# Routing of a token mixture of experts inside the attention's bodies, deeper block loads, spread gathers, and a causal mask on TensorE

## What was changed

Both causal layers have their bodies written out instead of a loop (the outer phase keeps its loop). In layer 0 the body of batch i also takes the statistics of batch i-1 and routes batch i-2: GpSimd normalises (VectorE did), TensorE transposes, gates and ranks into the two spare banks, VectorE does the gate in ten pieces between its maxima, and GpSimd scatters four sets of rows in that body and four in the next. Only the last batch is left for behind the layer. The blocks' row loads have three slots and stand three ahead of the store; GpSimd issues the weight loads. The gathers have two buffers and are spread over eight steps of a layer 1 body. The first pass's mask is a second matmul into the same bank (identity times a triangle of -1e30, bf16, 128 columns), and `maxima` is a plain reduction.

```diff
+        XSLOT = 3
+        blk_x = [q_parts[:, n, :].bitcast(F32) for n in range(XSLOT)]
...
+        fetched = [w1_sb[:, 2 * n:2 * n + 2, :].rearrange("p n (c d) -> p (n c) d", c=TC) for n in range(2)]
+        route_xn = [w1_sb[:, 4 + n, :].rearrange("p (c d) -> p c d", c=TC) for n in range(2)]
...
+            if ph is not outer:
+                for b in range(NB + 1):
+                    body(n + b, b % 2, b > 0, b < NB, b < NB - 1)
+                return
             body(n, 0, False, True, True)
             with eng.Fori(0, (NB - 4) // 2) as j:
                 body(j * 2 + (n + 1), 1, True, True, True)
@@ -357,6 +365,10 @@
             body(n + NB - 2, 0, True, True, True)
             body(n + NB - 1, 1, True, True, False)
             body(n + NB, 0, True, False, False)
+
+        def routed_at(ph, i, ago):
+
+            return ph is layer[0] and i >= ago
...
             def fill_block(j):
-                e = sp.value_load(blk_expert[0:1, j:j + 1], min_val=0, max_val=E - 1)
-                wait(sp, tok["hidden"], (j - WSLOT + 1) * FC)
-                sp.dma_start(blk_w1[j % WSLOT], e_w1[0, bass.ds(e, 1), :, :].rearrange("o d f -> (o d) f"))\
-                    .then_inc(w1_loaded[j % WSLOT], 16)
-                r = sp.value_load(blk_row[0:1, j:j + 1], min_val=0, max_val=ROWS - BLK)
+                r = row_of[j] = sp.value_load(blk_row[0:1, j:j + 1], min_val=0, max_val=ROWS - BLK)
                 if j == 0:
                     sp.wait_ge(x_rows_out[0], FILLED + SCATTERED)
                     sp.wait_ge(x_rows_out[1], SCATTERED)
-                wait(sp, tok["blk_T"], j - 1)
-                sp.dma_start(blk_x[j % 2].rearrange("p (s d) -> p s d", s=2),
-                             routed[bass.ds(r, BLK), :].rearrange("(p s) d -> p s d", s=2)).then_inc(x_loaded[j % 2], 16)
+                wait(sp, tok["blk_T"], j - XSLOT + 1)
+                sp.dma_start(blk_x[j % XSLOT].rearrange("p (s d) -> p s d", s=2),
+                             routed[bass.ds(r, BLK), :].rearrange("(p s) d -> p s d", s=2)).then_inc(x_loaded[j % XSLOT], 16)
 
             def store_block(j):
-                r = sp.value_load(blk_row[0:1, j:j + 1], min_val=0, max_val=ROWS - BLK)
                 sp.wait_ge(tok["y_ready"], j + 1)
-                sp.dma_start(routed[bass.ds(r, BLK), :].rearrange("(p s) d -> p s d", s=2),
+                sp.dma_start(routed[bass.ds(row_of[j], BLK), :].rearrange("(p s) d -> p s d", s=2),
                              blk_y[j % 2].rearrange("p (s d) -> p s d", s=2)).then_inc(y_rows_out[j % 2], 16)
 
-            fill_block(0)
-            fill_block(1)
+            for j in range(XSLOT):
+                fill_block(j)
             for j in range(NBLK):
-                if j + 2 < NBLK:
-                    fill_block(j + 2)
+                if j + XSLOT < NBLK:
+                    fill_block(j + XSLOT)
                 store_block(j)
...
+            def fetch(b, par, m):
+
+                if m == 0:
+                    wait(pool, tok["place_now"], b + 1)
+                    wait(pool, tok["finished"], b - 1)
+                pool.indirect_dma_start(out=fetched[par][:, m, :], out_offset=None, in_=routed[:, :],
+                                        in_offset=bass.IndirectOffsetOnAxis(ap=place_now[par][:, m:m + 1], axis=0))\
+                    .then_inc(rows_fetched[par], 16)
+
+            def route_rstd(b):
+
+                pool.wait_ge(tok["stats_done"], R0 + b + 1)
+                pool.tensor_scalar(var_eps2[:, :], mean_var2[:, :, 1], EPS, None, ALU.add).then_inc(tok["rstd_chain"], 1)
+                pool.wait_ge(tok["rstd_chain"], b * 3 + 1)
+                pool.tensor_tensor(rstd2[:, :], var_eps2[:, :], minus_half[:, 0:TC], ALU.pow).then_inc(tok["rstd_chain"], 1)
+
+            def route_normalise(b, piece):
+
+                t = route_xn[b % 2]
+                if piece == 0:
+                    wait(pool, x_rows_out[b % 2], b // 2 * (16 * 2 * TC) + (0 if b % 2 else FILLED) if b > 1 else 0)
+                    wait(pool, tok["xT_ready"], R0 + b - 1 if b > 1 else 0)
+                    pool.tensor_tensor(t, tokens(yr, b), mean_var2[:, :, 0:1].to_broadcast([P, TC, P]), ALU.subtract)\
+                        .then_inc(tok["rstd_chain"], 1)
+                else:
+                    pool.wait_ge(tok["rstd_chain"], b * 3 + 3)
+                    pool.tensor_tensor(t, t, rstd2[:, :].unsqueeze(2).to_broadcast([P, TC, P]), ALU.mult)\
+                        .then_inc(tok["xn_ready"], 1)
+
+            def route_before(b):
+
+                pool.wait_ge(tok["chosen"], b + 1)
+                wait(pool, tok["rank_ready"], b)
+                n = b * (TC + 1)
+                pool.tensor_copy(before[:, 0, :], before[:, TC, :]).then_inc(tok["before_chain"], 1)
+                for c in range(TC):
+                    pool.wait_ge(tok["before_chain"], n + c + 1)
+                    pool.tensor_tensor(before[:, c + 1, :], before[:, c, :], chosen[:, c, :], ALU.add)\
+                        .then_inc(tok["before_chain"], 1)
+
+            def route_gap(b):
+                pool.wait_ge(tok["gap_ready"], b + 1)
+                pool.tensor_tensor(gap_exp[:, :], e_const[:, :], gap[:, :], ALU.pow).then_inc(tok["gap_exp"], 1)
+
+            def route_scatter(b, n):
+
+                c, m = n // 2, n % 2
+                if n == 0:
+                    if b == 0:
+                        pool.wait_ge(x_rows_out[0], FILLED)
+                    pool.wait_ge(tok["place_ready"], b + 1)
+                    pool.wait_ge(tok["xn_ready"], R0 + b + 1)
+                pool.indirect_dma_start(out=routed[:, :], in_=route_xn[b % 2][:, c, :], in_offset=None,
+                                        out_offset=bass.IndirectOffsetOnAxis(ap=place_all[:, b * TC + c, m:m + 1], axis=0))\
+                    .then_inc(x_rows_out[b % 2], 16)
+
+            FETCH_STEPS = (0, 1, 2, 9, 10, 11, 14, 15)
+            SCATTER_STEPS = (12, 13, 14, 15)
+            SCATTER_STEPS_NEXT = (0, 2, 10, 11)
...
-                                fetch(i + (3 - NB))
+                            if ph is layer[1] and k in FETCH_STEPS and cur and not (isinstance(i, int) and i >= 2 * NB - 3):
+                                fetch(i + (3 - NB), 1 - q, FETCH_STEPS.index(k))
+                            if routed_at(ph, i, 2):
+                                if k < 2:
+                                    route_normalise(i - 2, k)
+                                if k == 9:
+                                    route_before(i - 2)
+                                    route_gap(i - 2)
+                                if k in SCATTER_STEPS:
+                                    route_scatter(i - 2, SCATTER_STEPS.index(k))
+                            if routed_at(ph, i, 3) and k in SCATTER_STEPS_NEXT:
+                                route_scatter(i - 3, SCATTER_STEPS_NEXT.index(k) + 4)
...
+            for n in range(4, 2 * TC):
+                route_scatter(NB - 2, n)
+            route_before(NB - 1)
+            route_gap(NB - 1)
+            for n in range(2 * TC):
+                route_scatter(NB - 1, n)
+
+            pool.wait_ge(tok["table_ready"], 2)
+            for j in range(NBLK):
+                e = pool.value_load(blk_expert[0:1, j:j + 1], min_val=0, max_val=E - 1)
+                wait(pool, tok["hidden"], (j - WSLOT + 1) * FC)
+                pool.dma_start(blk_w1[j % WSLOT], e_w1[0, bass.ds(e, 1), :, :].rearrange("o d f -> (o d) f"))\
+                    .then_inc(w1_loaded[j % WSLOT], 16)
             for n in range(2):
                 pool.wait_ge(y_rows_out[n], 16 * ((NBLK + 1 - n) // 2))
-            fetch(0)
-            fetch(1)
-            fetch(2)
+            for b in range(3):
+                for m in range(2 * TC):
+                    fetch(b, b % 2, m)
...
+            def route_stats(b):
+                dve.wait_ge(layer[0].s["residual_done"], b + 1)
+                wait(dve, tok["xn_ready"], R0 + b)
+                for piece in range(TC + 1):
+                    statistics(piece, yr, b, stats2, mean_var2, tok["mv_chain"], tok["stats_done"], R0 + b)
...
+            def route_gate(b, piece):
+                w = weight_all[:, b * TC:(b + 1) * TC, :]
+                if piece == 0:
+                    dve.wait_ge(tok["logits_ready"], b + 1)
+                    dve.tensor_tensor(logits[:, :, :], MB[:, 0:TC * E].rearrange("p (c e) -> p c e", c=TC),
+                                      gate_bias[:, 0, :].unsqueeze(1).to_broadcast([P, TC, E]), ALU.add)\
+                        .then_inc(tok["logits_copied"], 1)
...
+            GATE_PIECES = {(8, 0): 0, (8, 1): 1, (8, 2): 2, (8, 3): 3, (9, 0): 4, (10, 0): 5, (10, 1): 6, (10, 2): 7,
+                           (10, 3): 8, (11, 0): 9}
...
-                    if ph.causal:
-
-                        dve.sem_inc(s_own_dve, 1)
```

(153 more changed lines are left out.)

175 lines of the change are left out of this document (38 added, 137 removed).

## The program it belongs to

```
for l in range(2):
    x = x + attn(ln(x, ln1_w[l], ln1_b[l]), ...)         # causal, 16 heads
    h = ln(x, ln2_w[l], ln2_b[l])
    moe = token_moe if l == 0 else seq_moe
    x = x + moe(h, ...)

def combine_weights(logits):                              # logits = h @ gate_w + gate_b
    vals, idx = top_k(logits, 2)
    w = softmax(vals)                                     # two weights for each token
    return scatter of w to the 8 experts

out = sum over experts e of (gelu(h @ w1[e] + b1[e]) @ w2[e] + b2[e]) * cw[..., e]
```

## Baseline

| | before |
|---|---|
| median of 3 runs | 2126.47 us (2125.37 to 2133.65) |
| profiled execution: time, span | 2135.64 us, 2134.0 us |
| outer attention, 0 to 520 us | TensorE busy 462.86 us |
| layer 0 attention, 520 to 945 us | VectorE busy 315.12 us, ScalarE 251.55, GpSimd 175.48 |
| routing, 945 to about 1090 us | GpSimd busy 84.94 us of 155 up to 1100 |
| blocks, about 1090 to 1474 us | 39 blocks, one each 10.15 us |
| gathers before layer 1, 1476 to 1515 us | 24 of 0.95 us, 0.30 us apart |
| layer 1 attention, 1552 to 1978 us | TensorE busy 357.39 us, VectorE 327.94 |
| sequence experts, 1978 to 2134 us | TensorE busy 122.83 us |
| one routing scatter on GpSimd | 0.96 us, and 0.30 us to the next |

### Profiler output for the unedited kernel

The page is one execution under the profiler, slowest core; times in us unless marked ns, Lnnn a source line. Parts: engine busy times, 40 slices in busy tenths (PEclk is TensorE's granted clock), DMA queues, the critical chain, the costliest instruction groups (busy, mean ns, idle before and its releaser), DMA issues.

```text
span 2134.0 us, 37286 instructions
## 1 busy us (share of the span) xinstructions
PE 1604.9 (75%) x9686; PEld 854.5 (40%) x9799; DVE 1174.9 (55%) x4024; ACT 958.4 (45%) x2082; POOL 685.9 (32%) x823
## 2 busy tenths in 40 slices
PE   4999899998798999942246666664178888998597
PEld 1233333333344444421135555554024434444375
DVE  3888788885687888823310000000077778985333
ACT  1466666667366666620022222221035555666332
POOL 5122222231444554235520000001545555442122
PEclk9899999999799999965566666676579999999798
DMA  4633333333222234000011111111333333220231
GB/s 111 169 81 80 88 87 87 93 100 85 60 62 62 61 76 91 17 20 27 26 58 52 56 51 50 50 54 44 78 70 71 71 71 70 61 61 2 57 108 53
DMA packets 95003, 142.53 MB, mean 67 GB/s; under 512 B 15351, under 2 KB 79054, under 8 KB 89934
## 3 DMA queue, kind: packets, MB, share of 16 engines
q1 hardware_dynamic: 89662, 112.27, 22.6%
q0 software_dynamic: 5152, 28.19, 3.9%
HBM read 90.44 MB, written 66.85 MB: 74 GB/s over the span
## 4 chain that ended last, share of the span: by engine, by line
PE 28%; issue 8%; POOL 7%; DMA 5%; DVE 4%; SPq 3%; ACT 1%; DVEq 0%; another core or an unknown queue 0%; ACTq 0%; POOLq 0%
PE bank L1788 7%; DMA work<-routed_rows_dram 4%; PE bank L1650 3%; PE bank L1635 3%; PE bank L1624 3%; POOL routed_rows_dram L843 3%; PE bank L1729 3%; PE bank L1736 3%; POOL w_sb L670 2%; PE bank L1803 1%; PE bank L1779 1%; PE bank L1591 1%; PE bank L1540 1%; SPq L543 1%; SPq L541 1%
## 5 line engine op out<-in xcount | busy, mean ns | idle before, releaser
L940 ACT ACTIVATE work<-bank 128x512 f32<-128x512 f32 (+3 forms) x1536 | 677.1, 492 | 458.8 <-PE bank L1635 368.9
L1624 PE MATMUL bank<-stacks 112*128 112x512 bf16 (+3 forms) x1536 | 506.0, 343 | 99.4 <-DVE row_max L1217 40.5
L1217 DVE CUSTOM_DVE_ANT_0 bank<-bank,mask_q 128x512 f32<-128x512 f32 (+3 forms) x1024 | 480.6, 510 | 117.4 <-PE bank L1624 72.2
L1635 PE MATMUL bank<-stacks 128*128 128x512 bf16 (+3 forms) x1423 | 455.8, 334 | 21.8 <-ACT work L940 12.9
L1220 DVE TENSOR_REDUCE row_max<-bank 128x1 f32<-128x512 f32 x512 | 326.5, 682 | 76.2 <-PE bank L1624 73.8
L1650 PE MATMUL bank<-work,Vt 128*32 128x512 f32 (+3 forms) x3072 | 333.2, 506 | 32.8 <-POOL work L727 26.3
L1635 PEld LDWEIGHTS bank<-stacks 128*128 128x128 bf16 x1536 | 154.0, 102 | 405.4 <-ACT work L940 306.5
L727 POOL TENSOR_SCALAR_AFFINE_SELECT work<-work 128x512 f32<-128x512 f32 x256 | 163.5, 640 | 394.5 <-ACT work L940 394.0
L1624 PEld LDWEIGHTS bank<-stacks 112*128 112x128 bf16 x1536 | 152.9, 100 | 185.2 <-DVE row_max L1217 71.2
L1429 DVE TENSOR_TENSOR work<-bank,qk_f 128x256 f32<-128x256 f32 x39 | 16.6, 425 | 377.9 <-PE bank L1788 377.9
L670 POOL DMA_INDIRECT w_sb<-routed_rows_dram,place_now x64 | 61.3, 958 | 418.2 <-DMA routed_rows_dram<-work 390.5
(11 more groups left out here) (225 smaller groups left out, 1748.2 us busy)
## 6 DMA issues: line engine op xcount, KB each, us to landing
stacks<-q_parts_dram SPq DMA_DIRECT2D x48, 384.0 KB, 5.5
stacks<-k_parts_dram SPq DMA_DIRECT2D x48, 384.0 KB, 5.8
work<-in_L_ffn_e_w_dram SPq DMA_DIRECT2D x39, 256.0 KB, 2.7
q_parts_dram<-q_parts SPq DMA_DIRECT2D x48, 192.0 KB, 2.7
w_sb<-in_L_ffn_e_w_dram SPq DMA_DIRECT2D x32, 256.0 KB, 3.0
q_parts_dram<-q_parts SPq DMA_DIRECT2D x48, 128.0 KB, 2.6
stacks<-shift SPq DMA_DIRECT2D x384, 2.0 KB
k_parts_dram<-k_parts SPq DMA_DIRECT2D x32, 192.0 KB
```

The source lines that it names most:

```text
L940: act.activation(probs(ph, step)[:, n, :], bank_k(ph, u)[:, 0:w], ACT.Exp, scale=SCALE).then_inc(s["exp_done"], 1)
L1217: dve.tensor_tensor_reduce(bank_q(ph, v)[:, 0:w], bank_q(ph, v)[:, 0:w], mask_q[:, S - w:S], 1.0, NEG, ALU.add, ALU.max, row_max[:, at:at ...
L1624: pe.matmul(bank_q(ph, v)[:, 0:w], Qs[q][h % 2][0:SHIFT_ROW, h // 2, c * P:(c + 1) * P], Ks[q][0:SHIFT_ROW, h // 2, 0:w], start=True, stop ...
L1635: pe.matmul(bank_k(ph, u)[:, 0:S - lo], Ks[q][:, h // 2, c * P:(c + 1) * P], Qs[q][h % 2][:, h // 2, lo:S], start=True, stop=True).then_in ...
```

## Forecast, written ahead of the run

It took engines waiting for each other in the routing and a store-to-load round trip in every block as the bounds; -108 - 190 + 10 + 65 - 18 = -241 gave 1885 us, range 1815 to 1970.

## Measured

Run time went down by 16.4%.

The changed kernel takes 1776.78 us (median of 4 runs, 1775.04 to 1782.88) against 2126.17 us: a ratio of 0.8355, 95% interval 0.8328 to 0.8383, or 349 us less. The two profiled executions have spans of 2134.0 and 1773.5 us. The profiled execution of the kernel before took 2135.64 us, 9.5 us more than its median, so the traces differ by 360 us and the medians by 349; where those 11 us lie is not known.

A forecast was written before the change was run, and what follows sets the result against it.

The forecast's parts named there:

- the blocks: Expert blocks: load round trip off the path, 4.9 us a block instead of 10.15, -190 us over 39 blocks.
- TensorE's pace in the blocks: Expert blocks: sixteen down matmuls at 1.95 us instead of 3.77; at the slower pace 7.5 us a block, -100 us.
- The routing's own stretch: Routing-only stretch of some 145 us before the blocks: only one batch's chain, 36 us, stays exposed, -108 us.
- Routing inside layer 0: Layer 0: about 5 us of VectorE, 4 us of TensorE and waits in each of seven bodies, +65 us.
- The mask: Both causal attention layers: 512 mask matmuls on TensorE in each, plain maximum gives VectorE little, +10 us together.
- The gathers: Gathers without the burst and with two buffers: -18 us.
- The slower case of 2150 us: Blocks stay load-bound at 10 us, routing's waits stall each body by 36 us: 2150 us; chance of slower 0.02.

## Looking back

### Why the direction was right and the size wrong

The forecast was 1885 us (-241 us, range 1815 to 1970), the measured time 1776.78 us. Direction and order of the parts were right: the blocks most, then the routing. Each of four terms was too cautious, and all on the same side. The parts below are measured in one trace of each kernel, and those differ by 360 us, not 349.

- **The main cause: the blocks, forecast -190 us, measured -229 us (374.0 to 145.2 us).** Before, SyncE issued the rows of block j+3 only behind the store of block j, so that store, load, transpose, down (a block's second matrix product) and bias made one circle of about 10.15 us a block. Asking for the rows one block earlier takes the circle off the path: with SyncE issuing the weights as before, and only the rows a block earlier, the blocks took 161.9 us, 212 us less than before. Moving the weights to GpSimd as well is the last 17 us; with the weights moved and the rows again two ahead the blocks took 259.6 us, 114 us less than before, and the kernel 1885.59 us. That mechanism was forecast. What failed is the period: it was put at up (the first product) 1.9, transpose 0.4, down 1.95 us and gaps, 4.9 us, and measured 3.74 us in most blocks, 3.82 us on average. There were almost no gaps, and the three durations (1.89 + 0.38 + 1.95 = 4.22 us in one block) overlap each other at their ends. For a period these durations must not be added; the starts have to be subtracted. The forecast's own numbers do not quite meet either: 10.15 - 4.9 us over 39 blocks is 205 us, while its 190 is what 384 us less 39 blocks of 4.9 us gives; not every block took 10.15 us, the last two turns only 4.48 and 1.79 us.
- **TensorE's pace in the blocks, forecast to rise: right.** The granted clock went from 0.68 to 1.00 of 2.4 GHz, and the sixteen down matmuls from 3.77 to 1.95 us. As a cause it is the smaller part: with the old issue order and 16 matmuls more for TensorE during the wait, the clock was at 1.00, down took 2.05 us and a block 8.28 us, so that the pace by itself gave 69 of the 229 us. The extra matmuls fill that block to its end, so it could not have come near 3.74 us; but with the weights on GpSimd and the rows two ahead, and no extra matmuls, the clock was 0.95 and a block still took 6.8 us. The rest needs the circle to go. The Trainium skill, "TensorE: Matmul & The Clock Gate", section "Loop structure matters more than you think", has this pattern: a long DMA wait between matmuls brings TensorE to its lower clock, so the loop decides the pace. The trace agrees: the clock was 0.68 with a wait of about 3.2 us in most blocks, and 1.00 without.
- **The routing's own stretch, forecast -108 us, measured -125 us.** The chain that is left was put at 36 us and took 31.7 us to the first transpose. The larger error lies before the change: the stretch was cut at 945 us, about 145 us before the first block, but the last residual of layer 0 stood at 930.6 us, and the transpose of the first block at 1089.8: 159 us. A stage should be cut at an instruction, not at a round number of the timeline.
- **Routing inside layer 0, forecast +65 us, measured about +28 us.** Layer 0 got 32.3 us longer, of which the mask matmuls are 4.6 (with the mask put back into VectorE's maximum layer 0 was that much shorter). That leaves 4.0 us a body for seven bodies, not 9.3. It is a difference of single traces, and layer 0 varied by 12 us between runs with the same layer 0; what writing its loop out gave back was not tried alone. The work was counted for VectorE and TensorE as if it came on top of what they do, with waits in order beside it. The line below, of the waits of the changed kernel between 560 and 930 us (total, times, longest), shows the largest wait that the routing makes for TensorE, on GpSimd's running counts; it is 1.1 us a time.

```profile
PEld bank L1621 <- POOL before L711: 6.9, 6, 1.8
```

- **The mask, forecast +10 us for both layers, measured +7 us for the kernel: right in sign, near in size.** With the mask put back into VectorE's maximum the kernel took 1769.98 us. Layer 0 was then 4.6 us shorter; in layer 1 the traces show no cost of the mask (272.8 us with it on TensorE, 272.7 us without, from its first residual up to its last body). The Trainium skill, "VectorE: DVE Perf Modes", section "Rules for kernel authors", calls `tensor_reduce` the slowest operation of VectorE and advises to restructure. Here it was the quicker of the two instructions, 638 ns for 512 columns against 670 ns with the mask added in the same instruction, so the trace does not bear out "slowest" for this pair; the 32 ns were not enough to pay for the mask matmuls.
- **The gathers, forecast -18 us, measured -40 us for all of layer 1 and what stands ahead of it.** The burst of eight gathers held GpSimd for 10 us in each of five bodies, and the masks of the probabilities, which TensorE waits for, stood behind it. With the burst put back the kernel took 1805.25 us, 28.5 us more. The forecast gave 18 us to the burst and the buffers together. The second buffer accounts for 8: the 24 gathers ahead of layer 1 took 38 us and now take 30. That leaves some 3 us (40 - 28.5 - 8.3). The last body of layer 1, which has no gathers, was 7 us longer than before, at a granted clock of 0.71 in that trace; with the blocks' rows asked for two ahead the same body took 32.7 us at 0.97, as before the change. So up to 10 us more were gained elsewhere in layer 1; this was not isolated, and loops written out and spread weighted sums are candidates.

The range missed because its lower end left only 70 us below the forecast, while four terms erred the same way: 39 us in the blocks, 17 in the routing's stretch, 37 in layer 0 and some 22 in layer 1 with its gathers. The slower case of 2150 us was added up wrong as well: 36 us more in each of seven bodies, with the blocks as before, gives some 2260 us. Neither that stall nor blocks of 10 us came about.

### What to carry to other kernels

When a loop stores a result and then loads the input of a later turn on one queue, follow the circle from the store to the matmul that feeds the next store: its length is the period, and one more load in flight removes it altogether where a shorter issue only trims it. Work in order on a queue that another engine needs each step (masks on GpSimd here) should be spread one piece to a step, since a burst of 10 us cost 5.7 us each time. Adding independent work to engines that already wait for each other cost here less than half of the busy time and waits that were counted for it.

### What the runs showed of the hardware that was not expected

With the weights on GpSimd and the rows still two ahead, TensorE kept 0.95 of its clock with a wait of about 2.1 us in most blocks of 6.8 us; before the change it had 0.68 with about 3.2 us in 10.15: two circles of the same shape at different paces. So taking 1.2 us out of SyncE's part of the circle (in most blocks the rows went out 1.6 us and not 2.8 us behind the bias) gave 3.4 us a block: down fell from 3.77 to 2.05 us with it, and the transpose began 2.2 us and not 2.6 us behind the issue of its rows. Within that run the two transposes that waited longest, 3.15 and 2.71 us, were followed by a down of 3.22 and 3.77 us; two more slow ones stood behind waits of 2.10 and 1.37 us. And with the issue order of before, 16 matmuls that nobody reads, 3.62 us of TensorE's time in each block, made the block 1.9 us shorter.
